# Convolution products as pairs of 64-row half passes instead of stacked 128-row passes

### What is the reference?

```
h = _gn(x)                                        # 32 groups of 2 channels, over 48 x 48
logits = conv1x1(h, coupler_w) + coupler_b        # 8 logits a pixel
sel = softmax(logits, axis=1); sel = sel / sel.sum(axis=1)
conv = conv3x3(h, w, pad=1).reshape(8, 8, 64, 48, 48) + bias
out = x + einsum('bschw,bshw->bchw', conv, sel)
```

### What does the change do?

The operand buffer holds the heads and the tails of the first point in its lower 64 partitions and those of the second point in the upper 64 (third and fourth points likewise). A product has 64 rows and runs in half of the array; the products of a tile's two points are issued in turn, each into its own PSUM bank, nine for each point. Weights have a head and a tail for each half (the upper half's with the middle tap negated, or the taps in reverse), in place of four sets and two mixed ones. The fills copy each point once. The weights are prepared with fewer operations, and the first sums of one tile, not two, are seeded by products with negated operands.

```diff
-            def point_rows(x, j, at, dst, fresh, rows=range(K)):
-                for r in rows:
-                    nc.tensor.matmul(dst, x[:, 0, at + r * PW:at + r * PW + P], w_head[:, j, r, :],
-                                     start=fresh and r == 0, stop=False, skip_group_check=True)
-            def point_fifth(b, j, at, dst):
-                after = slice(at + 2 * PW, at + 2 * PW + P)
-                nc.tensor.matmul(dst, op[b][:, 0, j, after] if j == 0 else op_two[b][:, j - 2, after], w_tail[:, j, 1, :],
-                                 start=False, stop=False, skip_group_check=True)
-            def point_tails(x, j, at, dst):
-                return nc.tensor.matmul(dst, x[:, 1, at:at + P], w_tail[:, j, 0, :],
-                                        start=False, stop=True, skip_group_check=True)
...
+            HALVES = (slice(0, C), slice(C, P))
+            TERMS = ((0, w_head), (1, w_head), (0, w_tail))
+            def shared(b, j, t, dsts, fresh, term, rows=range(K)):
+                part, w = TERMS[term]
+                for r in rows:
+                    at = t * P + r * PW
+                    for lanes, dst in zip(HALVES, dsts):
+                        last = nc.tensor.matmul(dst, op[b][lanes, part, j, at:at + P], w[lanes, j, r, :],
+                                                start=fresh and term == 0 and r == 0, stop=term == 2 and r == K - 1,
+                                                skip_group_check=True)
+                        yield last
+            def point_pair(b, j, t, dsts, fresh, begin=False):
+                if begin:
+                    pe.wait_ge(w_heads[j], 1)
+                for term in range(len(TERMS)):
+                    if begin and term == 2:
+                        pe.wait_ge(w_tails[j], 1)
+                    *_, upper, lower = shared(b, j, t, dsts, fresh, term)
+                return upper, lower
...
             def first_points(i, n, filled=False):
-                for a in range(2):
-                    first_point(i, a, n)
+                upper, lower = point_pair(b, 0, t, banks(i), True)
+                upper.then_inc(m1_done, 1)
+                lower.then_inc(m2_done, 1)
             def last_points(i, n, begin=False):
-                for a in range(2):
-                    if not begin or i >= SEEDED:
-                        pe.wait_ge(seeded, n * 2 * TILES + 2 * i + a + 1 + 2 * LOOK)
-                    point(b, 2 + a, t, pair[s][:, a, :], False, begin and i == 0).then_inc(y_done, 1)
+                if not begin or i >= SEEDED:
+                    pe.wait_ge(seeded, n * 2 * TILES + 2 * i + 2 + 2 * LOOK)
+                upper, lower = point_pair(b, 1, t, banks(i), False, begin and i == 0)
+                upper.then_inc(y_done, 1)
+                lower.then_inc(y_done, 1)
...
-            pe.wait_ge(first_pt[0], 16 * F_PARTS)
+            for k in range(2):
+                pe.wait_ge(first_pt[k], 16 * FIRST_PARTS)
             first_sums()
...
             def fill_ops(b, g, m):
...
+                for part, (done, src) in enumerate(((h_done, v_head), (t_done, v_tail))):
+                    wait(done, m * NP + 2 * g + 2)
+                    for half_of_array in range(2):
+                        at = C * half_of_array
+                        sp.dma_start(op[b][at:at + C, part, g, :], src[lo:lo + C, 2 * g + half_of_array, :]) \
+                            .then_inc(ops_in[b][g], 16)
```

More of the change, by code:

```diff
@@ L69 @@
 F_PARTS = 4
+FIRST_PARTS = 2
 BIAS_TILES = 3
@@ L77 @@
 EVEN_TILES = 3
-SEEDED = 2
+SEEDED = 1
 NEG_COLS = (K - 1) * PW + SEEDED * P
@@ L84, with program @@
 LOAD_AT = 14
-def program(nc, x, x_pix, weight, weight_mix, constants, out):
+def program(nc, x, x_pix, weight, constants, out):
     with ExitStack() as ctx:
@@ L97, in program @@
         w_junk = sb("w_junk", [P, K, N])
[L98 to L103, removed]
+        w_sum2 = sb("w_sum2", [P, N])
+        w_pt2 = sb("w_pt2", [P, N])
+        w_head = sb("w_head", [P, 2, K, N], F16)
+        w_tail = sb("w_tail", [P, 2, K, N], F16)
+        w_max_part = sb("w_max_part", [P, K + 1])
         w_max = sb("w_max", [P, 2])
@@ L154, in program @@
         sel_now = sb("sel_now", [P, PIX * (SETS + 1)])
-        op = [sb(f"op{b}", [P, 2, NP, PADDED], F16) for b in range(2)]
+        op = [sb(f"op{b}", [P, 2, 2, PADDED], F16) for b in range(2)]
         op_neg = sb("op_neg", [P, 2, NEG_COLS], F16)
-        op_two = [sb(f"op_two{b}", [P, 2, PADDED], F16) for b in range(2)]
         m1_sb = sb("m1_sb", [P, LOOK, N])
@@ L177, in program @@
         w_bank = ctx.enter_context(nc.psum_tensor("w_bank", [P, N], F32))
-        w_outer = y_out[1][:, :, :, :].rearrange("p t a c -> p (t a c)")[:, 0:N]
-        w_pt1 = [pair[2][:, 0, :], pair[2][:, 1, :], w_bank[:, :]]
+        w_pts = [w_bank[:, :], pair[2][:, 1, :], w_pt2[:, :]]
         logit_ps = side[:, 0:PIX * SETS]
@@ L190, in program @@
         w_added = sem("w_added")
-        w_point1 = sem("w_point1")
-        w_point2 = sem("w_point2")
+        w_added_up = sem("w_added_up")
         w_row2 = sem("w_row2")
[L194 to L198, removed]
+        w_row2_outer = sem("w_row2_outer")
+        w_middle = sem("w_middle")
+        sign_made = sem("sign_made")
+        w_heads = [sem(f"w_heads{k}") for k in range(2)]
+        w_tails = [sem(f"w_tails{k}") for k in range(2)]
         c_heads = sem("c_heads")
@@ L225, in program @@
         first_late = sem("first_late")
-        rest_in = [sem(f"rest_in{g}") for g in range(2)]
         logit_done = sem("logit_done")
@@ L292, in fill_ops @@
             def fill_ops(b, g, m):
[L294 to L331, removed]
@@ L333, in rest_fill @@
-            def rest_fill(g):
[L335 to L349, removed]
+                lo = C * b
@@ L351, in load_res @@
+            def rest_fill(g):
+                cols = slice(PW + FIRST_PAIRS, PADDED)
+                for part, (done, src) in enumerate(((h_done, v_head), (t_done, v_tail))):
+                    wait(done, 2 * g + 2)
+                    for half_of_array in range(2):
+                        at = C * half_of_array
+                        sp.dma_start(op[0][at:at + C, part, g, cols], src[0:C, 2 * g + half_of_array, cols]) \
+                            .then_inc(ops_in[0][g], 16)
             def load_res(b, n):
@@ L367, in _ @@
                 sp.dma_start(w_raw[:, r, :, :].rearrange("p b n -> p (b n)"), weight[:, r, :]).then_inc(w_loaded[r], 16)
-            sp.dma_start(w_mix[:, :, :].rearrange("p b n -> p (b n)"), weight_mix).then_inc(w_mix_loaded, 16)
             for k in range(2):
-                first_fill_head(k)
-                first_fill_tail(k)
-            first_fill_late()
+                wait(h_zero, k + 1)
+                first_fill(k, 0)
+            for k in range(2):
+                wait(t_first, k + 1)
+                first_fill(k, 1)
+            wait(h_first, NP - 2)
+            for k in range(2, NP):
+                first_fill(k, 0)
+            wait(t_first, NP)
+            for k in range(2, NP):
+                first_fill(k, 1)
             rest_fill(0)
@@ new lines, in shared, with whole @@
+                    for lanes, dst in zip(HALVES, dsts):
[3 more added lines that the diff above has]
+                        yield last
+            def whole(x, t, dst, fresh, term, rows=range(K)):
+                part, w = TERMS[term]
+                for r in rows:
+                    at = t * P + r * PW
+                    last = nc.tensor.matmul(dst, x[:, part, at:at + P], w[:, 0, r, :],
+                                            start=fresh and term == 0 and r == 0, stop=term == 2 and r == K - 1,
+                                            skip_group_check=True)
+                return last
@@ new lines, in point_pair, with banks @@
+            def point_pair(b, j, t, dsts, fresh, begin=False):
+                if begin:
+                    pe.wait_ge(w_heads[j], 1)
+                for term in range(len(TERMS)):
[3 more added lines that the diff above has]
+                return upper, lower
+            def banks(i):
+                return pair[i % SETS_OF_BANKS][:, 0, :], pair[i % SETS_OF_BANKS][:, 1, :]
@@ L463, in first_sums @@
             def first_sums():
-                dsts = [(i, pair[i][:, a, :]) for i in range(2) for a in range(2 if i < SEEDED else 1)]
                 for r in range(K):
                     pe.wait_ge(w_heads[0], r + 1)
[L468 to L473, removed]
@@ L474, in first_sums @@
-                last.then_inc(m1_done, 2)
-                pe.wait_ge(w_point2, 2)
-                point(0, 0, 2, pair[2][:, 0, :], True).then_inc(m1_done, 1)
-            def second_heads():
-                pe.wait_ge(first_pt[1], 16 * (F_PARTS + 1))
-                pe.wait_ge(w_heads[1], 1)
-                for i in range(SEEDED, 3):
-                    point_rows(op[0][:, :, 1, :], 1, i * P, pair[i][:, 1, :], True)
+                    for i in range(2):
```

(131 more changed lines are left out.)

98 lines of the change are left out of this document (27 added, 71 removed).

### What did one profiled run look like?

The page is one execution under the profiler, slowest core; times in us unless marked ns, Lnnn a source line. Parts: engine busy times, 40 slices in busy tenths (PEclk is TensorE's granted clock), DMA queues, the critical chain, the costliest instruction groups (busy, mean ns, idle before and its releaser), DMA issues.

```text
span 328.8 us, 5474 instructions
## 1 busy us (share of the span) xinstructions
PE 322.4 (98%) x1690; PEld 154.0 (47%) x1690; DVE 266.9 (81%) x478; ACT 118.9 (36%) x214; POOL 234.0 (71%) x331
## 2 busy tenths in 40 slices
PE   7899999999999999999999999999999999999995
PEld 7445444445444444444544444444544444444443
DVE  4798988997799877877799877877699977777775
ACT  1878673365121164447111164366111111111112
POOL 6451978999975888899843988899843798434443
PEclk9999999999999999999999999999999999999999
DMA  7969796049930992059930794039810596020002
GB/s 273 330 133 266 188 219 150 2 110 219 252 80 0 234 223 61 3 134 200 253 74 2 194 215 105 0 80 242 162 30 0 156 217 145 0 58 14 2 0 73
DMA packets 29990, 41.93 MB, mean 128 GB/s; under 512 B 1744, under 2 KB 22864, under 8 KB 29584
## 3 DMA queue, kind: packets, MB, share of 16 engines
q1 hardware_dynamic: 29232, 37.82, 48.3%
q10 hardware_dynamic: 736, 3.85, 4.0%
HBM read 12.56 MB, written 4.72 MB: 53 GB/s over the span
## 4 chain that ended last, share of the span: by engine, by line
PE 88%; DVE 7%; DMA 2%; issue 1%; ACT 1%; SPq 0%; POOL 0%; DVEq 0%; ACTq 0%
PE pair L432 54%; PE pair L443 18%; PE pair L438 14%; DMA consts<-constants 2%; PE side L425 1%; DVE v_tail L1133 1%; DVE w_tail L1073 1%; DVE v_pts L1119 0%; DVE last_mixed L996 0%; DVE w_tail L1102 0%; DVE w_tail L1096 0%; DVE w_tail L1082 0%; SPq L364 0%; DVE w_pt L1090 0%; DVE half L977 0%
## 5 line engine op out<-in xcount | busy, mean ns | idle before, releaser
L432 PE MATMUL pair<-w_head,op 128*128 128x512 f16 x870 | 234.4, 379 | 0.1
L432 PEld LDWEIGHTS pair<-w_head,op 128*128 128x128 f16 x870 | 84.8, 98 | 102.0 <-DVE half L977 0.6
L443 PE MATMUL pair<-w_tail,op 128*128 128x512 f16 x290 | 109.9, 379 | 0.0
L719 ACT ACTIVATE m_sb<-pair 128x512 f32<-128x512 f32 x70 | 41.8, 597 | 180.4 <-PE pair L443 176.6
L1262 POOL TENSOR_TENSOR quarter<-half 128x256 f32<-128x256 f32 x71 | 52.0, 732 | 60.0 <-DVE half L977 59.5
L957 DVE TENSOR_TENSOR pair<-pair,sel_now 128x512 f32<-128x512 f32 x68 | 47.5, 698 | 39.7 <-PE pair L443 39.0
L977 DVE TENSOR_TENSOR half<-pair,high 128x512 f32<-128x512 f32 x71 | 49.1, 692 | 10.7 <-DVE high L958 1.0
L438 PE MATMUL pair<-w_tail,op_two 128*128 128x512 f16 x144 | 54.6, 379 | 0.0
L941 DVE TENSOR_TENSOR pair<-pair,m_sb 128x512 f32<-128x512 f32 x70 | 48.2, 689 | 0.0
L943 DVE TENSOR_TENSOR pair<-m_sb,pair 128x512 f32<-128x512 f32 x70 | 47.9, 684 | 0.0
L958 DVE TENSOR_TENSOR high<-pair,sel_now 128x512 f32<-128x512 f32 x68 | 46.3, 680 | 0.0
(11 more groups left out here) (134 smaller groups left out, 203.4 us busy)
## 6 DMA issues: line engine op xcount, KB each, us to landing
op<-v_head SPq DMA_DIRECT2D x14, 600.0 KB, 8.3
x_res<-x_pix SPq DMA_DIRECT2D x8, 576.0 KB, 7.2
op_two<-v_head SPq DMA_DIRECT2D x14, 300.0 KB, 9.2
op<-v_tail SPq DMA_DIRECT2D x14, 300.0 KB, 7.2
op<-v_head SPq DMA_DIRECT2D x14, 288.0 KB, 8.6
out<-y_out SPq DMA_DIRECT2D x7, 576.0 KB, 3.9
x_raw<-x ACTq DMA_DIRECT2D x3, 1152.0 KB, 12.3
w_raw<-weight SPq DMA_DIRECT2D x3, 768.0 KB, 8.6
```

Source lines behind the costliest of these rows:

```text
L432: nc.tensor.matmul(dst, x[:, 0, at + r * PW:at + r * PW + P], w_head[:, j, r, :], start=fresh and r == 0, stop=False, skip_group_check=True)
L443: return nc.tensor.matmul(dst, x[:, 1, at:at + P], w_tail[:, j, 0, :], start=False, stop=True, skip_group_check=True)
L719: act.activation(m1_sb[:, i % LOOK, :], pair[i % SETS_OF_BANKS][:, 0, :], ACT.Copy) \
```

### How fast was the old version?

| | |
|---|---|
| median of 3 runs | 330.84 us (330.43 to 330.97) |
| profiled execution, its own time | 330.62 us |
| its span in the profile | 328.8 us |
| PE (TensorE) busy | 322.4 us, 98%, 1690 matmuls |
| PEld (weight load) busy | 154.0 us, 47% |
| DVE (VectorE) busy | 266.9 us, 81% |
| ACT (ScalarE) busy | 118.9 us, 36% |
| POOL (GpSimd) busy | 234.0 us, 71% |
| granted TensorE clock | 0.9 or more in all 40 slices |
| share of the chain that ended last | PE 88%, DVE 7%, DMA 2% |

### What did the forecast say?

The prediction took TensorE's nearly gapless chain to bound the kernel, with VectorE the next limit. From 330.8 us it took 15.1 for slots saved and added 1 for stands, start and end cancelling: about 317 us, range 311 to 325.

### What happened to the run time?

Faster: a run takes 3.5% less time than it did.

The changed kernel takes 319.26 us (318.95 to 319.58), the kernel before in the same runs 330.74 us: a ratio of 0.9654, 95% interval 0.9637 to 0.967, or 11.5 us less.

The account below looks back on a forecast made before the run.

Parts of the forecast that it names:

- Two half products in one slot: TensorE, each tile: thirty-six half products, pair halves streaming at the same time, take eighteen slots, 3.88 us a tile.
- The gain of 15.1 us on TensorE's stretch: TensorE's chain up to the multiply at 322.05 us: 1251 slots, 269.3 us, in place of 284.4, all on the chain.
- VectorE as the next limit, 1 us in all: VectorE needs 3.4 of 3.88 us a tile; TensorE seldom stands for seeds; 1 us allowed, with statistics and softmax.
- Start and end cancel: Start: less VectorE weight work, but first sums wait for both points' fills; end: even pixels' sum 1.1 us later; net nothing.
- The other side, 585 us by halves that do not overlap: TensorE's pairs: loads or banks serialize the halves, the 1251 slots double, about 585 us; chance of slower 0.19.

### Why was the prediction right, and where it was not?

The kernel gained 11.5 us, 330.74 to 319.26 us, because TensorE, which had set its pace, has eighteen product slots a tile in place of nineteen (a slot is the 0.216 us from one 512-column product's start to the next). The forecast was 317 us. In the profile the span went from 328.8 to 317.6 us, and the parts add up: 15.0 us of slots saved, less 1.4 around blocks of 128-row products, 1.4 for stands of TensorE, 0.9 at the start and 0.1 at the end.

**Two half products in one slot: right.** From one tile's multiply to the next it is 3.88 us, the forecast 18 x 0.216, where it was 4.10. With four of nine products in the upper half left out, at the full clock, the kernel took 319.0 us, no less than with all: the second product of a pair is free. With one pair a tile made twice, nineteen slots again, it took 332.9 us, more than the 331.2 of the kernel before in the same runs, so nothing else in the change brought a gain. The Trainium skill says in "TensorEngine Tiling (Array Packing)", Tiling Modes, that different tiles can execute loads and matmuls in parallel; these runs agree.

**The gain of 15.1 us on TensorE's stretch: 12.2 measured.** The stretch from the first product behind the halving of tile 0's sum to the end of the last product went from 290.3 to 278.0 us. Of the 2.9 missing, the stands named next took 1.4. Another 1.4 lies where 128-row and 64-row products meet, which the forecast left out: TensorE's gap on each side of the small group sums and of the logits is about 0.10 us after the change, a group sum delays the pairs by 0.63 us in place of 0.36, and a logit block by 1.54 to 1.56 in place of 1.35, three times each. The Trainium skill says in the same section of "TensorEngine Tiling (Array Packing)" that a change of mode drains the engine, and the gaps of 0.10 us agree with it. The last 0.1 is pace, 0.2159 us a slot against 0.2158. One reading of the forecast was wrong without harm: it took the multiply at 322.05 us for the last tile's and counted 1321 products up to it. It is that of the last tile but one, and the 1321st product ends at 323.93 us; the seventy slots saved are 15.1 us either way.

**VectorE as the next limit, 1 us in all: right in kind and nearly in size.** TensorE stands 1.08 us in the first round and 0.31 us before the last tile, both times for the seeds. The first stand comes of VectorE's wait of 1.08 us for GpSimd's power and of the shift of 1.87 us behind it. With the power made earlier, beside the two edits of the start, that stand went, and 0.34 us came back at the end of the round; the median went from 317.5 to 317.1 us, which is within the noise. Spare time was short in the first round, as forecast, and a stand taken away there partly moved to the next place.

**Start and end cancel: the term that was mis-sized.** The end was to cost 1.1 us; from the last product to the end of the span it is 5.0 us, before 4.9. The start was to give about as much back; it cost 0.94 us. VectorE's shorter work for the weights did not help, since the chain at the start now runs through TensorE. The change takes a sum of weights off TensorE, the engine stands for 1.5 us, and the granted clock is then 0.50 from 18 to 20 us, so that the first sums end at 27.7 us. With small matmuls in that pause they ended at 25.9 us, but the kernel took 319.1 us, as TensorE then waited for a fill; with the load that held up this fill moved as well it took 317.5 us, and the stretch began 1.05 us earlier than before the change, about what the forecast had hoped for. The load moved alone was not run, so how much of the 1.75 us is the clock's stays open. It can be little: with the pause filled, three executions at a clock of 1.00 throughout took 318.9 to 319.2 us.

**The other side, 585 us by halves that do not overlap: did not come,** and its condition was milder than feared. With the nine products of the lower half issued ahead of the nine of the upper half the kernel took 359.4 us, and with threes in turn 319.0 us, because TensorE starts a product of the free half ahead of its turn, past up to three earlier products in the rows of the first of these runs. That a kernel with one of nine upper products did take 585.0 us is a coincidence of numbers: there the clock was halved, not the pairing.

### What carries over to other kernels?

When the products of the engine that sets the pace do not fill its 128 rows evenly, two streams of 64 rows in the two halves of the array take one slot a pair. Count slots, not products, and then subtract what the count leaves out: here 12.2 of the 15.1 us came through on TensorE's stretch. Before moving work off the limiting engine, look at what fills its place: here an idle stretch of 1.5 us stood ahead of the first sums, and in the profiled execution they ran at half the clock for their first 2 us and more. And a stand that is read from the chain of waits ends where its engine really stops working: take that engine's own rows, or the size comes out too large (2.8 us read, 1.08 us measured).

### What did the hardware show that was not expected?

- With eight of nine products of the upper half left out, the granted clock fell to 0.50 at 30 us and stayed there to the end, although TensorE was busy for 574.7 of 583.0 us; with four of nine left out it was 1.00. Ahead of the fall TensorE stood 1.4 us. With nine and nine in a row and with the fills doubled the clock fell at the same place behind a like stand, and it was back at 1.00 from 34 us on. Where between one and five of nine it turns was not tried.
- TensorE started half products ahead of their turn, past up to three earlier ones, when their half of the array was free.
- A VectorE operation on one column took 1.87 us beside a GpSimd operation of 2.11 us and ended within 0.02 us of it; begun later beside a like operation it took 1.35 us and again ended within 0.02 us of GpSimd's operation; beside shorter ones it took 0.46 us. That the one holds up the other was not tried by itself.
